# Moving the second expert pass one turn forward in a software-pipelined hybrid kernel, with an own order for each turn and some VectorE work on ScalarE

### What is the reference?

```python
    x = x + _L0_attn_a_ref(_layernorm(x, axis=-1), ...)   # RWKV: time mix (wkv recurrence), then channel mix
    x = x + _L0_ffn_ref(_layernorm(x, axis=-1), ...)      # 8 experts, top 2; adds to the tokens it reads
    x = x + _L0_attn_b_ref(_layernorm(x, axis=-1), ...)   # convolution, two gates, linear recurrence, RMS norm
    x = x + _L0_ffn_ref(_layernorm(x, axis=-1), ...)      # the same experts a second time
```

### What was edited?

- `ORDER` and `REC_TURN`: batches 0 and 1 take positions 5 and 6 (turns 9 and 10) and batch 7 takes position 7 (turn 10). Later recurrences move forward too: turn 12 now has two (positions 9 and 10), and turn 16 has two instead of three.
- `PLACES`: the second expert pass sits in turns 11 (3 tiles), 12 (3), 13 (3), 14 (5), 15 (5) and 16 (4); before, it had 3, 5, 5, 5 and 5 tiles in turns 12 to 16.
- The common functions for a turn are replaced on all engines by a function for nearly every turn, with an order of its own (5 to 7 keep a common one). The orders of turns 10 and 11 are shown as an example.
- The high part is taken by ScalarE (`ACT.Copy`) for three channel mixes and five recurrences. For eight recurrences ScalarE makes the square of the decay by a second `Exp` with a doubled scale (`log_a8`), so that VectorE has one operation instead of two in `scales`.
- The number and the sizes of the matmuls stay as they are.

```diff
-REC_TURN = [4, 5, 6, 7, 8, 9, 10, 10, 11, 12, 13, 14, 15, 16, 16, 16]
+
+ORDER = [2, 3, 4, 5, 6, 0, 1, 7, 8, 9, 10, 11, 12, 13, 14, 15]
+REC_TURN = [4, 5, 6, 7, 8, 9, 10, 10, 11, 12, 12, 13, 14, 15, 16, 16]
 DOUBLE = 10
 TAIL = 16
 TURNS = range(-1, TAIL + 1)
 MERGE_TURN = 9
+LATE = (7, 10)
 NX = 6
 NHID = 3
 
 
-SECOND_SET = (13, 15)
-HAT_IN_HIDDEN = 7
+SECOND_SET = (14,)
+HAT_IN_HIDDEN = (5, 7)
 HAT_IN_MIDDLE = 14
 
-SWAPPED = ((8, 12), (9, 13))
+
+HI_OF_MIXES = (9, 10, 12)
+HI_OF_RECS = (5, 6, 7, 9, 10)
+SQUARES = (5, 6, 7, 8, 9, 10, 14, 15)
...
 
 PLACES = {3: "bcd", 4: "abcd", 5: "abcd", 6: "abcd", 7: "abcd", 8: "abcd",
-          12: "bcd", 13: "axbcd", 14: "axbcd", 15: "axbcd", 16: "abcde"}
+          11: "bcd", 12: "bcd", 13: "bcd", 14: "axbcd", 15: "axbcd", 16: "abcd"}
 TILE_AT = {key: n for n, key in enumerate((i, place) for i in TURNS for place in PLACES.get(i, ""))}
 assert len(TILE_AT) == 2 * NT
 TURN_OF = {n: i for (i, _), n in TILE_AT.items()}
 
-NORM_TURN = [3, 11]
+NORM_TURN = [3, 10]
 
...
 def hat_of(p):
-    return {HAT_IN_HIDDEN: 2, HAT_IN_MIDDLE: 1}.get(p, 0)
+    return 2 if p in HAT_IN_HIDDEN else int(p == HAT_IN_MIDDLE)
 
...
+            def high_of_mix(b):
+                await_step(act, fk, b - 1, f"f{FC - 1}")
+                act.wait_ge(mix2.sem, mix2.count(b, "k1"))
+                nc.scalar.activation(xfk[0][:], xfk_whole, ACT.Copy).then_inc(mix2_hi.sem, 1)
+
+            def high_of_conv(p):
+                s = rec_sets[set_of(p)]
+                await_step(act, rec, previous(p, set_of), "h1")
+                await_step(act, gin_b, previous(p, set_of), "b")
+                act.wait_ge(conv.sem, conv.count(p, "c01"))
+                nc.scalar.activation(s.cv_parts[0], s.cv[:], ACT.Copy).then_inc(conv_hi.sem, 1)
+
...
                                          scale=log_a4[:, c:c + 1]).then_inc(decays_made.sem, 1)
+                if p in SQUARES:
+                    for c in range(DC):
+                        nc.scalar.activation(s.om[:, c, :], s.rg[:, c, :], ACT.Exp, bias=log_a8[:, c:c + 1],
+                                             scale=log_a8[:, c:c + 1]).then_inc(squares.sem, 1)
 
             def root_of(p):
                 s = rec_sets[set_of(p)]
                 act.wait_ge(rec_om.sem, rec_om.count(p, "om"))
-                nc.scalar.activation(s.om[:], s.om[:], ACT.Ln).then_inc(root.sem, 1)
+                nc.scalar.activation(s.om[:], s.om[:], ACT.Ln, scale=-1.0).then_inc(root.sem, 1)
                 act.wait_ge(root.sem, root.count(p, "ln"))
                 nc.scalar.activation(s.om[:], s.om[:], ACT.Exp, scale=0.5).then_inc(root.sem, 1)
 
...
+            def turn_10():
+                value_columns(10)
+                freed(ev2, 9, "e1")
+                rec_products(5)
+                channel_key(9, 0)
+                recept_columns(10)
+                channel_key(9, 1)
+                freed(fin, 5, f"f{TC - 1}")
+                transposes_rec(6)
+                channel_key(9, 2)
+                freed(ev3, 6, "c1")
+                receptances(9)
+                channel_key(9, 3)
+                channel_key(9, 4)
+                channel_value(9, 0)
+                channel_value(9, 1)
+                freed(fr_out, 9, "s")
+                transposes_in(11)
+                gate_products(6, [(relu, 9, f"f{j}") for j in (2, 3, 4)])
+                channel_value(9, 2)
+                channel_value(9, 3)
+                freed(ev1, 11, "e1")
+                outputs(10)
+                channel_key(9, 5, 6)
+                channel_key(9, 6, 6)
+                freed(zsum, 10, "z")
+                transposes_rec(7)
+                channel_key(9, 7, 6)
+                keys(11)
+                freed(ev3, 7, "c1")
+                transposes_mid(10)
+                channel_value(9, 4)
+                freed(ev2, 10, "e1")
+                rec_products(6)
+                channel_value(9, 5)
+                channel_value(9, 6)
+                gate_products(7, [(relu, 9, "f7"), (kvr_out, 11, "k0"), (kvr_out, 11, "k1")])
+                channel_value(9, 7)
+
...
-            def turn_behind(i, q, p):
-                gate_products(q, [(relu, i - 2, "f7"), (kvr_out, i, "k0"), (kvr_out, i, "k1")])
-                value_columns(i)
-                recept_columns(i)
-                channel_key(i - 1, 0)
-                channel_key(i - 1, 1)
-                freed(fin, q - 1, f"f{TC - 1}")
-                receptances(i - 1)
-                channel_key(i - 1, 2)
-                channel_value(i - 1, 0)
-                channel_key(i - 1, 3)
-                channel_value(i - 1, 1)
-                channel_key(i - 1, 4)
-                freed(fr_out, i - 1, "s")
-                rec_products(q)
-                channel_value(i - 1, 2)
-                channel_key(i - 1, 5)
-                channel_value(i - 1, 3)
-                channel_key(i - 1, 6)
-                channel_value(i - 1, 4)
-                freed(fin, q, f"f{TC - 1}")
-                transposes_in(i + 1)
-                channel_key(i - 1, 7)
-                channel_value(i - 1, 5)
-                freed(ev1, i + 1, "e1")
-                outputs(i)
-                channel_value(i - 1, 6)
-                channel_value(i - 1, 7)
-                freed(zsum, i, "z")
-                transposes_rec(p)
-                freed(ev3, p, "c1")
-                transposes_mid(i)
-                keys(i + 1)
-                gate_products(p, [(relu, i - 1, "f7"), (kvr_out, i + 1, "k0"), (kvr_out, i + 1, "k1")])
-
...
+            def turn_11():
+                value_columns(11)
+                recept_columns(11)
+                channel_key(10, 0)
+                freed(ev2, 10, "e1")
+                receptances(10)
+                channel_key(10, 1)
+                channel_key(10, 2)
+                channel_key(10, 3)
+                channel_value(10, 0)
+                channel_value(10, 1)
+                channel_value(10, 2)
+                channel_value(10, 3)
+                freed(fr_out, 10, "s")
+                rec_products(7)
+                tile_in(23)
+                channel_key(10, 4)
+                channel_key(10, 5)
+                tile_up(23, 0)
+                channel_key(10, 6)
+                tile_up(23, 1)
+                freed(fin, 7, f"f{TC - 1}")
+                transposes_in(12)
+                channel_value(10, 4)
+                channel_value(10, 5)
+                channel_key(10, 7)
+                freed(ev1, 12, "e1")
+                transposes_rec(8)
+                tile_down(23)
+                freed(ev3, 8, "c1")
+                outputs(11)
+                tile_in(24)
+                tile_up(24, 0)
+                gate_products(8, [(relu, 10, f"f{j}") for j in (7, 5, 6)])
+                tile_up(24, 1)
+                channel_value(10, 6)
+                tile_down(24)
+                freed(zsum, 11, "z")
+                transposes_mid(11)
+                tile_in(25)
+                keys(12)
+                value_columns(12)
+                freed(ev2, 11, "e1")
+                rec_products(8)
+                tile_up(25, 0)
+
...
-            def split(src, parts, st, b, name):
-                await_step(dve, st, b, name)
-                nc.vector.tensor_copy(parts[0][:, :, :], src).then_inc(st.sem, 1)
-                dve.wait_ge(st.sem, st.count(b, "hi"))
-                nc.vector.tensor_tensor(parts[1][:, :, :], src, parts[0][:, :, :].bitcast(F32), ALU.subtract).then_inc(st.sem, 1)
+            def high_part(src, parts, hi):
+                nc.vector.tensor_copy(parts[0][:, :, :], src).then_inc(hi.sem, 1)
+
+            def low_part(src, parts, run, hi, lo):
+                dve.wait_ge(hi.sem, hi.count(run, "hi"))
+                nc.vector.tensor_tensor(parts[1][:, :, :], src, parts[0][:, :, :].bitcast(F32), ALU.subtract)\
+                    .then_inc(lo.sem, 1)
...
+                if b in HI_OF_MIXES:
+                    await_step(dve, fr, b - 1, "f")
+                    mixed_part(mix2, xfr, "fmix_r")
+                    low_part(xfk_whole, xfk, b, mix2_hi, mix2_lo)
+                else:
+                    dve.wait_ge(mix2.sem, mix2.count(b, "k1"))
+                    high_part(xfk_whole, xfk, mix2_hi)
+                    low_part(xfk_whole, xfk, b, mix2_hi, mix2_lo)
+                    await_step(dve, fr, b - 1, "f")
+                    mixed_part(mix2, xfr, "fmix_r")
...
-                split(s.cv, s.cv_parts, conv, p, "c01")
-
-            def convolve(p):
-                taps(p)
-                split_taps(p)
+                if p not in HI_OF_RECS:
+                    dve.wait_ge(conv.sem, conv.count(p, "c01"))
+                    high_part(s.cv, s.cv_parts, conv_hi)
+                low_part(s.cv, s.cv_parts, p, conv_hi, conv_lo)
 
             def scales(p):
                 s = rec_sets[set_of(p)]
-                dve.wait_ge(decays_made.sem, decays_made.count(p, "a1"))
```

(226 more changed lines are left out.)

2235 lines of the change are left out of this document (1468 added, 767 removed).

### What did one profiled run look like?

One profiled execution on the slowest core, in us unless ns is written; L12 is line 12 of the kernel. 1 busy time (PEld: TensorE's weight loads), 2 busy tenths in 40 slices (PEclk: granted clock), 3 DMA queues, 4 the chain that ended last, 5 costly groups with the idle time before them and its releaser, 6 DMA issues. The chain is left out here.

```text
span 1473.3 us, 17011 instructions
## 1 busy us (share of the span) xinstructions
PE 1263.6 (86%) x6050; PEld 1015.7 (69%) x6050; DVE 980.9 (67%) x1488; ACT 737.3 (50%) x1120; POOL 678.5 (46%) x533
## 2 busy tenths in 40 slices
PE   3499879999999999999959677898999999989871
PEld 1276658787878878787737555586787787778761
DVE  7787774577676576757979688954766566363632
ACT  3363444564645555474727353644473554645550
POOL 4325652336263544626848456644437055162204
PEclk9699989999999999999979898999999999999896
DMA  5000034434343343532110002022434434342243
GB/s 167 15 15 15 0 97 129 139 97 158 100 132 115 106 152 101 155 96 93 54 32 16 1 0 89 4 93 97 154 104 144 136 121 143 129 143 65 68 147 103
DMA packets 98371, 137.27 MB, mean 93 GB/s; under 512 B 9000, under 2 KB 83752, under 8 KB 98280
## 3 DMA queue, kind: packets, MB, share of 16 engines
q1 hardware_dynamic: 87408, 119.93, 25.5%
q0 software_dynamic: 4256, 10.24, 2.6%
q10 hardware_dynamic: 6624, 6.03, 1.2%
HBM read 119.64 MB, written 16.54 MB: 92 GB/s over the span
## 5 line engine op out<-in xcount | busy, mean ns | idle before, releaser
L495 POOL TENSOR_TENSOR rstd<-varis,half_neg 128x4 f32<-128x4 f32 x64 | 99.0, 1548 | 424.1 <-DVE varis L1777 239.7
L1348 PE MATMUL psum<-fwv,hid 128*128 128x256 f32 x1024 | 244.0, 384 | 14.7 <-ACT hid L814 14.4
L1348 PEld LDWEIGHTS psum<-fwv,hid 128*128 128x128 f32 x1024 | 196.3, 192 | 48.1 <-ACT hid L814 17.9
L1387 PEld LDWEIGHTS psum<-xst,ew 128*128 128x128 f32 x1472 | 181.5, 196 | 34.1 <-ACT xst L879 15.5
L1387 PE MATMUL psum<-xst,ew 128*128 128x128 f32 x1472 | 186.2, 281 | 18.4 <-ACT xst L879 10.9
L1395 PE MATMUL psum<-ew,hidt 128*128 128x256 f32 x736 | 169.8, 384 | 11.1 <-ACT hidt L885 11.1
L1395 PEld LDWEIGHTS psum<-ew,hidt 128*128 128x128 f32 x736 | 139.6, 192 | 37.3 <-ACT hidt L885 14.2
L1260 PE MATMUL psum<-ident,xhat 128*128 128x128 f32 x376 | 58.0, 306 | 75.6 <-POOL xhat L499 68.7
L1260 PEld LDWEIGHTS psum<-ident,xhat 128*128 128x128 f32 x376 | 49.4, 159 | 84.4 <-issue 60.0
L602 POOL DMA_INDIRECT xs<-xf_rows,token_of_slot x46 | 60.8, 1322 | 100.5 <-PE psum L1375 87.8
L885 ACT ACTIVATE hidt<-psum 128x512 f32<-128x512 f32 x92 | 54.9, 597 | 96.7 <-PE psum L1387 96.2
(11 more groups left out here) (221 smaller groups left out, 2745.2 us busy)
## 6 DMA issues: line engine op xcount, KB each, us to landing
ew<-in_w SPq DMA_DIRECT2D x92, 1024.0 KB, 5.4
rows_ring<-in_x SPq DMA_DIRECT2D x14, 512.0 KB, 5.0
out<-rows_ring SPq DMA_DIRECT2D x14, 512.0 KB, 7.7
ys_rows<-ys ACTq DMA_DIRECT2D x46, 128.0 KB, 4.7
xf_rows<-ew SPq DMA_DIRECT2D x2, 1024.0 KB, 4.4
xf<-in_x SPq DMA_DIRECT2D x2, 512.0 KB, 4.5
space<-in_f_w_key SPq DMA_DIRECT2D x1, 1024.0 KB, 7.4
fwv<-in_f_w_value SPq DMA_DIRECT2D x1, 1024.0 KB, 9.9
```

The lines of the kernel that those rows point to most:

```text
L495: pool.tensor_tensor(dst, src, half_neg[:, 0:src.shape[1]], ALU.pow).then_inc(done, 1)
L1348: last = nc.tensor.matmul(rows4[:, k, :], hid[:, j % NHID, k * P:(k + 1) * P], fwv[:, j, :], start=j == 0 and k % 2 == 0, stop=j == FC - 1 ...
L1387: last = nc.tensor.matmul(bank_e[:, j * P:(j + 1) * P], ew1[:, c, at:at + P], xst[:, c, :], start=c == 0, stop=c == DC - 1)
```

### How fast was the old version?

| quantity | value |
|---|---|
| time, median of 3 runs | 1477.14 us (1476.16 to 1477.16) |
| profiled execution: its own time | 1475.19 us |
| profiled execution: span | 1473.3 us |
| PE busy | 1263.6 us, 86% |
| DVE busy | 980.9 us, 67% |
| ACT busy | 737.3 us, 50% |
| POOL busy | 678.5 us, 46% |
| granted TensorE clock, mean | 0.941 |

### Did it help?

Run time went down by 5.0%.

The changed kernel took 1402.77 us (median of 4 runs, 1401.28 to 1405.22) beside 1476.65 us for the kernel before (median of 4, 1474.63 to 1477.16). The ratio is 0.9504, with a 95% interval of 0.9487 to 0.9521. It is faster by 73.9 us, more than twice the 35 us that were forecast, and under the low end of the range. The profiled execution has a span of 1399.5 us.

What follows compares the result with a forecast made beforehand. TensorE sets the pace with expert tiles; between the passes, latency through VectorE, ScalarE and GpSimd does. Gains of 18, 5, 4, 5 and 3 us sum to 35 us: 1477 - 35 = 1442 us, range 1422 to 1466 us.

Steps and rivals of the forecast that it cites:

- Tiles into the stretch without tiles: Between the passes: three tiles in turn 11 fill 23 us of TensorE's 61.4 us idle time; 18 us counted.
- VectorE's relief: Turns 9 to 12: VectorE loses a high part and a squaring for most recurrences, some 9 us; 5 us counted.
- The last turn and the first turns: End, 1350 to 1440 us: two recurrences instead of three, 5 us; first turns: new orders may give 3 us.
- The clock: Between the passes: less idling and a clock nearer to 1.0 take 4 us off the same matmuls.
- The other side: Turns 11 to 16: fixed orders and table switches stall TensorE beyond the gain; about 1486 us, chance of slower 0.10.

### Why the prediction had the direction right and the size wrong

The forecast was 1442 us, with 1422 to 1466 us as the range; measured were 1402.8 us, from 1476.7 us. The largest single cause is the one that was named, the second expert pass starting one turn earlier: 33.6 us, nearly twice what was counted. But the step of the prediction that missed by most is another: the new orders and the moved recurrences, counted at 5 + 3 us, gave 29.9 us. The relief of VectorE was short as well.

- **Tiles into the stretch without tiles (counted 18 us; measured 33.6 us).** With the changed kernel's tiles held back to turns 12 to 16 and all its other work left in place, it took 1436.4 us instead of 1402.8 us. The mechanism was right; the size failed. The price of a tile had been read from TensorE's busy time in its two matmul groups, 7.7 us, and of 23 us for three tiles 5 us were taken off because VectorE "keeps its own work" there. Turn by turn, two tiles more in turn 13 cost 23.0 us (106.7 us instead of 83.7 us), one tile more in the last three turns cost 17.0 us, and three tiles more between the passes, in turns 11 and 12, cost only 4.9 us. The 33.6 us hold for one placement of the held-back tiles: another, with a late gather and the last tile at the very end, took 1470.7 us.
- **VectorE's relief (counted 5 us; measured 9.6 us).** With high parts and squares back on VectorE the kernel took 1412.4 us; with the tiles held back as well, the same step cost 9.9 us. The forecast put the work taken off in turns 9 to 12 at some 9 us, but the recurrences of these turns alone have five of the high parts (0.87 us) and six of the squares (1.48 us), 13 us by its own prices; over the whole span VectorE's busy time differs by 14.9 us. About half of the gain, 5 us, lies between the passes, where VectorE was the busiest engine (79 to 86 us of each 100). It stands in TensorE's busy time and not in its idle time, which is 160 us with and without the relief: the same matmuls ran at a mean granted clock of 0.965 instead of 0.955. By which chain VectorE's work raises the clock was not followed. The Trainium skill, page "Perfetto Trace Analysis", section "Optimizing Scalar/DVE Operations", says that moving work to ScalarE can make sense where VectorE is saturated. This trace agrees: ScalarE pays more for the same operations (1.06 us instead of 0.71 to 0.87 us for a high part), and the kernel gains.
- **The last turn and the first turns (counted 5 + 3 us; the orders, the swap and the spread of recurrences together measured 29.9 us).** This term failed by 22 us, and in its place as well as its size. With tiles held back and VectorE's work restored the kernel still took 1446.3 us, 29.9 us under the one before. None of it shows in the first turns: in both kernels the first tile's up product starts at 214 to 215 us, the first pass is over by 684 to 685 us, and TensorE is busy 605 to 607 us up to 684 us. In the profiles, the piece between the passes is 13 us shorter, the piece with the second pass 21 us shorter and the rest behind the last tile's up product 6 us longer. In the second pass the kernel before had 42.8 us of TensorE's idle time, of which 31.2 us ended with ScalarE's copies and gelus of the tiles; with the new orders these waits are 12.5 us, and the idle time is 24.4 us. The forecast looked for idle time only from 1350 to 1440 us and passed over 23.5 us of it from 1000 to 1350 us (350 us less 326.5 us busy). Which part of the 29.9 us belongs to the orders and which to the two recurrences, instead of three, in turn 16 was not taken apart.
- **The clock (counted 4 us, as a gain of its own).** TensorE's busy time fell by 24.4 us (1263.6 to 1239.2 us) at the same matmuls, and the mean granted clock rose from 0.941 to 0.965. Filler matmuls in the kernel before, put into TensorE's waits and used for nothing else, raised the clock between the passes from 0.88 to 0.97. The kernel's own matmuls there then took about 12 us less, and the whole kernel took 1469.5 us, 6.7 us less. So about half of what the higher clock saved did not come out in the time (the fillers themselves may have held up part of it), and the counted 4 us were of the right order for the clock alone in that kernel. In the changed kernel no run separates it, and it must not be added to the other terms: undoing the relief of VectorE lengthened TensorE's busy time by 10.5 us, and holding the tiles back by 11.0 us, so most of the 24.4 us is inside the 9.6 us and the 33.6 us.
- **The other side (more waits in turns 11 to 16, 1486 us).** It did not happen: TensorE's idle time from the first to the last tile of the second pass fell from 42.8 to 17.6 us, with two recurrences in turn 12.

In short: the second pass's earlier start gave 33.6 us, the relief of VectorE 9.9 us, the orders and the other moves of recurrences 29.9 us, together 73.4 us of 73.9 us.

### What carries over to other kernels?

The price of a piece of work in a full, in-order pipeline is the difference of two turns that hold one piece more or less, not its engine's busy time: here 10.3 to 11.5 us instead of 7.7 us, and 17.0 us in the last turns. Where a stretch waits on chains of other engines, work moved into it can be nearly free (4.9 us for three tiles). Of the work taken off VectorE, two thirds to three quarters came out (9.6 us of 14.9 us, 9.9 us of 13.1 us). Look for idle time in the full stretches too: short waits inside the tiles' own chains were worth more here than the long ones at the end. A low granted clock beside long waits need not be the loss that it looks like; fillers, shorter than the waits, show the least that it costs.

### What did the runs show of the hardware?

GpSimd's time for one and the same operation differed a lot between the two kernels. The normalisation of 128x256 elements, before and then after (groups by form; busy, mean ns of one):

```profile
L499 POOL TENSOR_SCALAR xhat<-rows_ring,negmean,rstd 128x256 f32<-128x256 f32 x112 | 93.1, 840 | 8.5 <-POOL rstd L495 7.5 <-issue 1.0
L499 POOL TENSOR_SCALAR y<-rows_ring,negmean,rstd 128x256 f32<-128x256 f32 x56 | 71.0, 1279 | 3.0 <-POOL rstd L495 3.0
```

```profile
L518 POOL TENSOR_SCALAR xhat<-rows_ring,negmean,rstd 128x256 f32<-128x256 f32 x108 | 118.9, 1114 | 10.6 <-POOL rstd L514 6.6 <-PE psum L1780 3.0 <-issue 1.0
L518 POOL TENSOR_SCALAR y<-rows_ring,negmean,rstd 128x256 f32<-128x256 f32 x56 | 57.9, 1046 | 3.0 <-POOL rstd L514 3.0
```

One form went from 840 to 1114 ns and the other from 1279 to 1046 ns, with no change in the operation. With the new orders kept but VectorE's work restored and the tiles held back, the two forms took 1092 and 1085 ns, near the kernel after; so it goes with the orders and the swap, not with the other two parts of the change. The profile's spans on GpSimd are rough. The convolution's taps on VectorE (128x512) went from 787 to 852 ns as well. The Trainium skill, page "SBUF — State Buffer", section "SBUF: two separate sides", says that VectorE and GpSimd share a port pair as an exclusive lock, for VectorE's instructions in a two-port mode or with two inputs in SBUF, and that whichever starts first has the pair for its whole instruction while the other is blocked. The traces agree in so far as both engines' means move when their work is paired otherwise; no run here isolates the port.

The other surprise was the filler's price: a float32 matmul of 128x256 in the program stands as two records in the profile and takes 12.25 / 28 = 0.44 us (granted clock 0.99 over that stretch), so counts and means of PE's groups have to be read per record.
